# An S4 convolution layer and a top-16 expert layer: from four stages over 512-token groups to one loop over 16 tiles of 128 tokens

## The diff under test

The whole program is one loop over 16 tiles of 128 tokens. A (with the scores' weights and a column of ones beside it, 1,090 columns in all) and B are loaded once, cast to bf16, and stay on chip. x comes feature-major, an eighth of a tile (4 blocks of 128 features by 128 tokens) at a time, into a ring of 20 slots; x1 and then y are written over it, and y is stored from there. While tile p's A products run, the B products of tile p - 1 are woven in, and the convolution of tile p + 1 runs with the rest of those B products. The A products have x1 as the stationary operand and A moving, so their result is token-major. The first norm's statistics come from a second, token-major copy of the input by VectorE; a small round trip through device memory spreads mean and rate over the partitions, and GpSimd applies them. The second norm's squares are made by ScalarE and added up by GpSimd. The convolution goes in chunks of 256 elements. The setup squares the state matrix and grows the input and the output vectors in the same 16 steps. The core of the diff (of what is new, the VectorE, TensorE, GpSimd and SyncE parts of the loop):

```diff
-    xsp_f = nc.dram_tensor("xsp_f", [NS1, 128, NBLK * F1], F32, kind="Internal")
-    xsp_b = nc.dram_tensor("xsp_b", [NS1, 128, NBLK * F1], BF16, kind="Internal")
-...
+NT = 16
+NB = 32
+NQ = 8
+NCH = 16
+NR = 20
+...
+def b_after(c):
+    return (20 * (c + 1) + 15) // 16
+    ...
+    at_sb = alloc("at_sb", [128, NB * AW], BF16)
+    bt_sb = alloc("bt_sb", [128, 8 * 4096], BF16)
+    ring = alloc("ring", [128, NR * 512], F32)
+    x1b = alloc("x1b", [128, NB * 128], BF16)
+    ...
+        for k in range(16):
+            if k == 12:
+                v.wait_ge(a_T, 13)
+                v.tensor_add(PT[0].ap()[:, :], Tm[12].ap()[:, :], IDF).then_inc(v_P, 1)
+            v.wait_ge(p_S, k + 1)
+            v.tensor_copy(Sm[k + 1].ap()[:, :], pH[0].ap()[:, 0:128]).then_inc(v_S, 1)
+            if k == 0:
+                v.wait_ge(p_V, 1)
+                v.tensor_add(Vr.ap()[:, 255:256], pH[2].ap()[:, 0:1], col(wk, 46)).then_inc(v_V, 1)
+            elif k <= 8:
+                w = 1 << (k - 1)
+                v.wait_ge(p_V, k + 1)
+                v.tensor_copy(Vr.ap()[:, 256 - 2 * w:256 - w], pH[2].ap()[:, 0:w]).then_inc(v_V, 1)
+            if k >= 12:
+                vector_b(v, k - 12)
+            if k >= 13:
+                vector_pt(v, k - 12)
+            vector_half(v, k // 8, k % 8)
+            if k % 8 == 7:
+                vector_aggr(v, k // 8)
+    ...
+    def vector_x1(v, t, q):
+        v.wait_ge(t_cv, 8 * t + q + 1)
+        v.wait_ge(uld[q], 16 * (t + 1))
+        v.tensor_tensor(slot(t, q), pY[q % 2].ap()[:, :], slot(t, q), ALU.add).then_inc(v_x1, 1)
+    def vector_y(v, t, q):
+        v.wait_ge(t_o, 8 * t + q + 1)
+        v.wait_ge(v_x1, 8 * t + q + 1)
+        v.scalar_tensor_tensor(slot(t, q), pB[q % 2].ap()[:, :], 2.0, slot(t, q),
+                               ALU.mult, ALU.add).then_inc(v_y, 1)
+    ...
+            if p + 2 < NT:
+                for hh in range(8):
+                    vector_half(v, p + 2, hh)
+                vector_aggr(v, p + 2)
+            if p >= 1:
+                for q in range(3):
+                    vector_y(v, p - 1, q)
+            vector_gate_a(v, p)
+            if p + 1 == NT:
+                vector_gate_b(v, p)
+                vector_y(v, p - 1, 3)
+                vector_gate_c(v, p)
+                vector_gate_d(v, p)
+                for q in range(4, NQ):
+                    vector_y(v, p - 1, q)
+                continue
+            for c in range(NCH):
+                if c % 2 == 1:
+                    vector_x1(v, p + 1, c // 2)
+                    if c == 1:
+                        vector_gate_b(v, p)
+                    elif c == 5:
+                        vector_gate_c(v, p)
+                    elif c == 7:
+                        vector_gate_d(v, p)
+                if p >= 1 and b_after(c) // 4 > (b_after(c - 1) if c else 0) // 4:
+                    vector_y(v, p - 1, 2 + b_after(c) // 4)
+        for q in range(NQ):
+            vector_y(v, NT - 1, q)
+    ...
+    def tensor_chunk(t, n, c):
+        q, par = c // 2, c % 2
+        y0 = pY[q % 2].ap()[:, 256 * par:256 * par + 128]
+        y1 = pY[q % 2].ap()[:, 256 * par + 128:256 * par + 256]
+        xa, xc = xb(2 * c), xb(2 * c + 1)
+        h = st[c % 2].ap()[:, :]
+        if par == 0:
+            t.wait_ge(g_xn, 8 * n + q + 1)
+            if 8 * n + q >= 2:
+                t.wait_ge(v_x1, 8 * n + q - 1)
+            if n == 1 and c == 0:
+                t.wait_ge(a_cs, 3)
+        acc_mm(t, y0, cT0.ap()[:, :], xa, par == 0, False)
+        acc_mm(t, y1, cT1.ap()[:, :], xa, False, False)
+        m = acc_mm(t, y1, cT0.ap()[:, :], xc, False, c == 0)
+        if c:
+            t.wait_ge(s_st, 15 * n + c)
+        elif n >= 2:
+            t.wait_ge(s_ht, n - 1)
+        if c + 1 < NCH:
+            acc_mm(t, pS.ap()[:, 0:128], cE[0].ap()[:, :], xa, True, False)
+            ms = acc_mm(t, pS.ap()[:, 0:128], cE[1].ap()[:, :], xc, False, c == 0)
             if c:
+                ms = acc_mm(t, pS.ap()[:, 0:128], cM.ap()[:, :], h, False, True)
+            ms.then_inc(t_st, 1)
+        if c:
+            acc_mm(t, y0, cO.ap()[:, 0:128], h, False, True)
+            m = acc_mm(t, y1, cO.ap()[:, 128:256], h, False, True)
+        if par == 1:
+            m.then_inc(t_cv, 1)
+    def tensor_out(t, n, b):
+        q = b // 4
+        i = 8 * n + q
+        if b % 4 == 0:
+            t.wait_ge(s_ht, n + 1)
+            if i >= 2:
+                t.wait_ge(v_y, i - 1)
+            elif i == 0:
+                t.wait_ge(a_cs, 3)
+            if n == 0:
+                t.wait_ge(bld[q], 16)
+        for kb in range(8):
+            o = 4096 * q + 512 * kb + 128 * (b % 4)
+            m = acc_mm(t, pB[q % 2].ap()[:, 128 * (b % 4):128 * (b % 4 + 1)], bt_sb.ap()[:, o:o + 128],
+                       hT.ap()[:, 128 * kb:128 * (kb + 1)], kb == 0, kb == 7)
+        if b % 4 == 3:
+            m.then_inc(t_o, 1)
+    ...
     def prog_tensor(t):
         tensor_setup(t)
+        for c in range(NCH):
+            tensor_chunk(t, 0, c)
+        for p in range(NT):
+            for db in range(NB):
+                if db == 0 and p:
+                    t.wait_ge(gv, NGV * (p - 1) + 7)
+                if db % 4 == 0:
+                    t.wait_ge(s_xb, 8 * p + db // 4 + 1)
+                    if p == 0:
+                        t.wait_ge(ald[db // 4], 64)
+                for k in range(3):
+                    m = acc_mm(t, pH[k].ap()[:, 0:HW[k]], xb(db), a_rhs(db, k), db == 0, db == NB - 1)
+                if db % 4 == 3:
+                    m.then_inc(t_ax, 1)
+                if p == 0:
+                    for k, bank in enumerate((pB[0], pB[1], pY[0])):
+                        if db == 0 and k == 2:
+                            t.wait_ge(v_x1, 7)
+                        m = acc_mm(t, bank.ap()[:, 0:HW[k]], onesb.ap()[:, :], a_rhs(db, k), db == 0, db == NB - 1)
+                    if db == NB - 1:
+                        m.then_inc(t_cs, 1)
+                if p and db == 7:
+                    tensor_trans(t, p - 1)
+                if p and db % 8 == 7 and db > 7:
+                    for b in range(4):
+                        tensor_out(t, p - 1, 4 * (db // 8 - 1) + b)
+            t.wait_ge(g_acc, NACC * (p + 1))
+            acc_mm(t, pH[2].ap()[:, 353:354], acc.ap()[:, 0:128], onec.ap()[:, 0:1], False, True).then_inc(t_ss, 1)
+            done = 0
+            for c in range(NCH):
+                if p + 1 < NT:
+                    tensor_chunk(t, p + 1, c)
+                if p:
+                    while done < b_after(c):
+                        tensor_out(t, p - 1, 12 + done)
+                        done += 1
+        tensor_trans(t, NT - 1)
+        for b in range(NB):
+            tensor_out(t, NT - 1, b)
+    ...
+    def gpsimd_norm(g, t, q):
+        i = 8 * t + q
+        if q == 0:
+            g.wait_ge(mrl[t % 2], 16 * (t // 2 + 1))
+        g.wait_ge(uld[q], 16 * (t + 1))
+        if i >= 2:
+            g.wait_ge(g_xn, i - 1)
+        um4 = bass.AP(um[q % 2], 0, [[512, 128], [128, 4], [1, 128]])
+        g.tensor_tensor(um4, slot4(t, q), bass.AP(MR[t % 2], 0, [[256, 128], [0, 4], [1, 128]]),
+                        ALU.subtract).then_inc(g_p1, 1)
+        g.wait_ge(g_p1, i + 1)
+        if t:
+            g.wait_ge(t_ax, 8 * (t - 1) + q + 1)
+        g.tensor_tensor(bass.AP(x1b, 512 * q, [[NB * 128, 128], [128, 4], [1, 128]]), um4,
+                        bass.AP(MR[t % 2], 128, [[256, 128], [0, 4], [1, 128]]), ALU.mult).then_inc(g_xn, 1)
+    def gpsimd_acc(g, t):
+        n0 = NACC * t
+        if t:
+            g.wait_ge(t_ss, t)
+        for q in range(1, NQ):
+            g.wait_ge(s_sq, 8 * t + q + 1)
+            if q == 1:
+                g.tensor_tensor(acc.ap()[:, :], sq[0].ap()[:, :], sq[1].ap()[:, :], ALU.add).then_inc(g_acc, 1)
+            else:
+                g.wait_ge(g_acc, n0 + q - 1)
+                g.tensor_tensor(acc.ap()[:, :], acc.ap()[:, :], sq[q % 2].ap()[:, :], ALU.add).then_inc(g_acc, 1)
+        g.wait_ge(g_acc, n0 + 7)
+        g.tensor_tensor(acc.ap()[:, 0:256], acc.ap()[:, 0:256], acc.ap()[:, 256:512], ALU.add).then_inc(g_acc, 1)
+        g.wait_ge(g_acc, n0 + 8)
+        g.tensor_tensor(acc.ap()[:, 0:128], acc.ap()[:, 0:128], acc.ap()[:, 128:256], ALU.add).then_inc(g_acc, 1)
     def prog_gpsimd(g):
+    ...
+    def sync_load(y, i):
+        t, q = i // 8, i % 8
+        if i >= 8 * NT:
+            return
+        if i >= NR:
+            y.wait_ge(yst[(i - NR) % 8], 16 * ((i - NR) // 8 + 1))
+        if t:
+            y.wait_ge(uld[q], 16 * t)
+        y.dma_start(out=slot(t, q), in_=bass.AP(u_fm, t * 128 * 4096 + 512 * q, [[4096, 128], [1, 512]])).then_inc(uld[q], 16)
+    def sync_store(y, i):
+        t, q = i // 8, i % 8
+        y.wait_ge(v_y, i + 1)
+        if t:
+            y.wait_ge(yst[q], 16 * t)
```

(249 more changed lines are left out.)

1239 lines of the change are left out of this document (300 added, 939 removed).

## The computation

```python
# u: [2, 8192, 4096]; rows = 16384, L = 4096
def layer1(x):                       # x is layer-normed
    B = Vc @ Bp
    step = exp(log_step)[0]
    K = s4_kernel(Lambda, p, q, B, Ct, step, L)   # real, length L
    y = irfft(rfft(x, 2 * L) * rfft(K, 2 * L))[..., :L]
    return y + D[0] * x
def layer2(x):                       # x is layer-normed
    scores = x @ Wr.T                # 64 experts
    top_vals, top_idx = top_k(scores, 16)
    G = scatter(softmax(top_vals))   # [rows, 64]
    h = einsum('nd,krd->nkr', x, A)  # 64 experts, rank 16
    return einsum('nkr,kdr->nd', h * G[:, :, None], B) * 2.0
x = u
x = x + layer1(layernorm(x))         # called x1 here
x = x + layer2(layernorm(x))         # called y here
```

## Baseline

| what | value |
|---|---|
| time, median of 3 runs | 1450.41 us (1447.28 to 1454.51) |
| span of the profiled execution, slowest core | 1438.3 us |
| spans of the 8 cores | 1423.0 to 1438.3 us |
| TensorE matmul busy | 985.6 us (69%), 3,766 instructions |
| VectorE busy | 460.4 us (32%) |
| ScalarE busy | 195.2 us (14%) |
| GpSimd busy | 179.3 us (12%) |
| moved by the DMA queues | 186.57 MB, mean 130 GB/s |
| chain that ended last | PE 41%, DMA 23%, DVE 12%, issue 9% |

### Its profile

How to read it: one execution, slowest core, us unless ns; L and a number is a source line. 1 busy time by engine, 2 the same in 40 slices (tenths; PEclk the granted TensorE clock), 3 DMA queues, 4 the chain that set the end, 5 groups by cost and what they waited for, 6 DMA issues and landing times.

```text
span 1438.3 us, 13185 instructions; the slowest of 8 cores (1423.0 to 1438.3 us)
## 1 busy us (share of the span) xinstructions
PE 985.6 (69%) x3766; PEld 394.1 (27%) x3837; DVE 460.4 (32%) x954; ACT 195.2 (14%) x402; POOL 179.3 (12%) x221
## 2 busy tenths in 40 slices
PE   2753475695695694263677678758769809998985
PEld 0332231121121121121223223322324304443432
DVE  4221243472472475115221221132220003433432
ACT  1300043323423321000000100010010000000000
POOL 6520004404404422000000000000000000000000
PEclk9755568888887887587778798778879959999998
DMA  8100049558455259982000200020023184777786
GB/s 194 66 0 6 2 174 302 198 154 285 147 169 153 88 154 182 212 242 117 1 1 0 117 1 0 0 117 0 0 43 75 47 216 161 278 263 249 245 297 231
DMA packets 25518, 186.57 MB, mean 130 GB/s; under 512 B 7592, under 2 KB 8361, under 8 KB 12522
## 3 DMA queue, kind: packets, MB, share of 16 engines
q1 hardware_dynamic: 9274, 84.52, 16.6%
q0 software_dynamic: 12720, 34.11, 13.4%
q10 hardware_dynamic: 3456, 67.11, 12.6%
HBM read 119.15 MB, written 83.89 MB: 141 GB/s over the span
## 4 chain that ended last, share of the span: by engine, by line
PE 41%; DMA 23%; DVE 12%; issue 9%; POOL 4%; another core or an unknown queue 4%; ACT 4%; DVEq 1%; SPq 1%; ACTq 0%; POOLq 0%
PE psA L787 16%; DMA XF<-xsp_f 11%; PE psA L822 5%; DMA xsp_b<-U 4%; PE psA L544 3%; POOL sqs L954 3%; DMA Bt_hi<-bt_in 3%; DMA xsp_f<-U 3%; PE ps L727 2%; PE ps L632 2%; DVE sqs L440 2%; PE psX L716 2%; PE psA L692 2%; DVE cvt L420 1%
## 5 line engine op out<-in xcount | busy, mean ns | idle before, releaser
L787 PE MATMUL psA<-X,At_sb 128*128 128x512 bf16 x1001 | 254.2, 414 | 2.1 <-issue 1.3
L822 PE MATMUL psA<-htl_b,Bt_hi 128*128 128x512 bf16 x502 | 134.1, 387 | 39.1 <-DMA Bt_hi<-bt_in 38.6
L531 DVE SCALAR_TENSOR_TENSOR XF<-psA,XF 128x512 f32<-128x512 f32 x128 | 88.3, 692 | 191.8 <-PE psA L822 109.4
L787 PEld LDWEIGHTS psA<-X,At_sb 128*128 128x128 bf16 x1024 | 106.8, 106 | 142.8 <-issue 45.8
L822 PE MATMUL psA<-htl_a,Bt_lo 128*128 128x512 bf16 x501 | 134.2, 388 | 13.1 <-DVE XF L531 12.4
L954 POOL TENSOR_TENSOR sqs<-ubf 128x512 bf16<-128x512 bf16 x128 | 131.3, 1056 | 67.5 <-PE ps L632 54.0
L629 PE MATMUL ps<-ubf,sumw 128*128 128x512 bf16 x125 | 64.8, 518 | 61.8 <-ACT ubf L836 60.0
L836 ACT CAST ubf<-U 128x512 bf16<-128x512 f32 x128 | 74.3, 617 | 172.0 <-PE ps L629 78.5
L692 PE MATMUL psA<-ln1w,cm_T 128*128 128x512 bf16 x309 | 95.6, 406 | 0.7 <-issue 0.5
L423 DVE TENSOR_TENSOR U<-U,cvt 128x512 f32<-128x512 f32 x128 | 89.9, 702 | 14.1 <-DVE cvt L420 0.9
L420 DVE TENSOR_TENSOR cvt<-psA,Rb 128x512 f32<-128x512 f32 x128 | 87.7, 685 | 11.3 <-PE psA L695 10.9
(11 more groups left out here) (167 smaller groups left out, 698.3 us busy)
## 6 DMA issues: line engine op xcount, KB each, us to landing
U<-u_in SPq DMA_DIRECT2D x16, 2048.0 KB, 8.4
xsp_f<-U ACTq DMA_DIRECT2D x16, 2048.0 KB, 11.7
XF<-xsp_f SPq DMA_DIRECT2D x32, 1024.0 KB, 5.5
y_out<-XF ACTq DMA_DIRECT2D x8, 4096.0 KB, 16.9
xsp_b<-U POOLq DMA_DIRECT2D x16, 1024.0 KB, 12.9
X<-xsp_b SPq DMA_DIRECT2D x3, 4096.0 KB, 12.2
At_sb<-at_in POOLq DMA_DIRECT2D x32, 256.0 KB, 36.1
X<-xsp_b SPq DMA_DIRECT2D x2, 2048.0 KB, 13.8
```

Of the source, the lines that this page charges most:

```text
L531: v.scalar_tensor_tensor(xf[:, dd * 512:(dd + 1) * 512], psA.ap()[:, pb * 512:(pb + 1) * 512], 2.0, xf[:, dd * 512:(dd + 1) * 512], ALU.mu ...
L787: t.matmul(psA.ap()[:, pb * 512:(pb + 1) * 512], At_sb.ap()[:, db * 1024 + kr * 128:db * 1024 + (kr + 1) * 128], blk_ap(xb, db), start=(db ...
L822: m = t.matmul(psA.ap()[:, pb * 512:(pb + 1) * 512], bt.ap()[:, (kb % 4) * DM + d * 128:(kb % 4) * DM + (d + 1) * 128], htl_ap(kb, s1 * 51 ...
```

## Measured

Change in run time: -25.3%.

The kernel took 1,078.6 us (median of 4 runs, 1,075.3 to 1,087.5) against 1,448.9 us: a ratio of 0.7465, 95% interval 0.7425 to 0.7504. Medians are of all runs; where one run of a kernel fell in the chip's slower state, the median of its other runs is about 2 us lower at most. The forecast was 775 us, 690 to 890. So the direction was right, and some 300 us of the expected gain did not come.

What follows compares the result with a forecast made beforehand. Before, staged work leaves TensorE idle; in the new loop TensorE's columns bound a tile. Start to 155 us, 14 tiles of 40 us (560), last gates, B products and stores 30: 745, plus 30 of unpriced waits: 775 us, range 690 to 890.

Steps and rivals of the forecast that it cites:

- 35 us of TensorE's columns: Loop, per 128 tokens: 34,848 columns for A, 15,616 for the convolution, 32,768 for B; 83,232 columns, 35.1 us.
- 5 us for gates, ring and clock: Added per tile: gate chain ahead of x1, ring loads waiting for stores that wait for y, clock below full.
- 40 us a tile: Loop: TensorE's 35.1 us of columns plus 5 us of waits and clock; 14 tiles make 560 us.
- GpSimd passes of 1.06 us, 25 us a tile: Loop: GpSimd's 24 passes of about 1.06 us take 25 us per tile, staying below TensorE's time.
- the first convolution at 70 us: Start: 16 serial f32 squarings at about 0.42 us a product, plus copies and small chains, about 70 us.
- the A products of tile 1 done at 155: Start: tile 1's A products end at 155 us, after setup and casting loads shared with the first tokens.
- the loads of A and B by bandwidth alone: Start: 17.3 MB of A and B need about 100 us on the casting queue, shared with the first tokens.
- Slower by way of ring, norm and statistics in a row: Loop: run one after another, 82 us a tile, about 1,335 us; slower only with 92 us, 1,470; chance slower 0.02.

## Looking back

### Why the prediction was right about the direction and wrong about the size

The change takes the kernel from 1,448.9 to 1,078.6 us, and the forecast was 775 us, 690 to 890.

- **The gain.** In the profiled executions the span falls by 364.6 us, 266.0 of them TensorE's busy time (985.6 to 719.6) and 98.6 its idle time. Before, the sums for the norms had 180 us of TensorE (groups of 64.8, 62.0 and 53.2 us) and the one-row corrections 64 us (51.8 and 12.3); the new loop has one product of a single column per tile in their place. The spill and reload of x1 are gone: 186.6 MB moved before, 121.9 after. A gap at the end of the convolution while A came in, 59 us with 15 us of matmuls, is gone too. This is read from the two traces; no run took one of them back.
- **Main cause of the shortfall: a 1 KB store that the forecast left out.** The change writes 128 means and 128 rates per tile to device memory as 256 pieces of 4 bytes, to read them back spread over the partitions. This is the step that failed: the forecast made a tile out of 35 us of TensorE's columns and 5 us for gates, ring and clock, and put this round trip at nothing. With the store left out from tile 3 on the kernel took 842.3 us, and left out in all tiles 800.7: 236 and 278 us less, of the 304 us by which the forecast was missed. With the same numbers written as 128 pieces of 8 bytes it took 959.2. So about 120 us go with each half of the pieces.
- **It is not only the issuer's wait.** The first reading of the trace, that SyncE stands behind the store in its list (16.5 us on the mean of 13 tiles), was true and not the whole cost: with ScalarE issuing the store the kernel took 1,029.9 us, only 49 less, since a load into the ring that was issued right behind the store took 19.16 us in place of its median of 3.9. In the changed kernel a load issued 0.47 us ahead of a store was held up too, for 16 us. What holds them up stays open. The DMA engines counted as busy at 44 GB/s around the 19.16 us load, but in the changed kernel they were busy 0.42 of one such stretch, and in another nothing moved for 7.9 us while SyncE still waited for the store. Shown is that the cost goes with the store and with the number of its pieces.
- **Forecast: 40 us a tile**, 35 of them TensorE's. The store was the missing term. The tile took 57.5 us with it, 50.2 with half the pieces and 41.7 without. The terms that were in the sum held: 156 ns for an A product of 353 to 368 columns and 56 ns for 128 columns with a weight load each, which makes the 35 us a tile. The 5 us on top for gates, ring and clock came to 6.6 once the store was out. While it was in, the clock was a loss of its own: between 300 and 700 us 0.85 was granted (0.99 without the store), and 0.63 and 0.66 in two stretches right behind a store; in the first of them, after an idle time of 8.45 us, 8 matmuls took 0.86 us in place of 0.45.
- **Forecast: GpSimd passes of 1.06 us, 25 us a tile.** This size was off: an f32 pass takes 1.27 us, so 24 of them make 30.5 us. GpSimd was idle over half of the span with the store in, 249.1 us of it waiting for loads into the ring, and busy 75% of 300 to 700 us without it, where TensorE was busy 92%. So it does not look to have bound the tile in either; no run made it faster.
- **Forecast: the first convolution at 70 us, the A products of tile 1 done at 155.** They came at 107 and 246 us. With the store left out from tile 3 on alone they came at 100 and 229, and left out in all tiles at 84 and 200: so the store explains 16 and 30 us, about half of the first delay of that run and two fifths of the second. The rest is seen in the trace and was not tested: VectorE waits 58 us for the token-major loads of tile 2 while the casting loads of B run, ScalarE waits 38.10 us for the statistics made from them, and has them in its list ahead of the states that TensorE needs. The forecast had priced the loads of A and B by bandwidth alone, at about 100 us, and put nobody behind them; without any store the loads of B, issued at 83.0 to 86.7 us, still took up to 69.4 us.
- **Slower by way of ring, norm and statistics in a row**, 82 us a tile, did not come about: it was 57.5. With the token-major loads left out the kernel took 1,034.5 us, 3.4 us a tile less, although the chain that ended last had given them 16% of the span: they run beside the A products, which took their place in the chain (22% in place of 4%).

### What to carry to other kernels

Count the pieces of every transfer in a loop, not only its bytes, and give the smallest one a price before the sum is closed: this 1 KB store cost 16 us of a tile's 57.5. When an issuer stands behind a transfer, see whether the transfers issued just ahead of it and behind it are late too before you give it to another issuer: here another issuer saved 49 us, half the pieces 119, and no store 236. And test an entry of the chain before you believe its share: one with 16% of the span was worth 4%.

### What the runs showed of the hardware

- From its issue until SyncE went on, a store of 256 pieces of 4 bytes took 10.4 to 21.2 us in the loop, 16.5 on the mean of 13 tiles, and one of 128 pieces of 8 bytes 4.6 to 11.7, 8.8 on the mean. Spread evenly over 16 engines that is 1.0 to 1.1 us per piece and engine in both (16.5 us / 16, and 8.8 / 8), an estimate from these times, and a mean under this kernel's traffic, not the price of a piece: with the token-major loads left out the same 256 pieces took 7.7 to 16.7 us, 12.0 on the mean, and under the load of A 33.
- The store makes one piece per number: the run without it from tile 3 on has 3,536 fewer packets (6,880 under 512 B against 10,416), 272 for each of 13 stores, 256 pieces and 16 more; with pairs there are 8,752, 128 fewer for each. The Trainium skill, "DMA: Bandwidth & Descriptors", section "Rules for kernel authors", says that a non-contiguous last dimension lowers to one descriptor per element and advises to make it contiguous; the trace agrees with the first, and the run with 128 pairs, 119 us faster, with the second.
- Transfers around such a store are held up: a 256 KB load issued 0.3 us behind it, from another issuer, took 19.16 us, one issued 0.47 us ahead of it, from the same issuer, 16 us, and a 256 KB store of y issued 4.8 us behind it, from another issuer, some 15.8 us; the medians of their kinds are 3.9, 4.3 and 2.4.
